# Pair products of a recommendation tower: two more wide column groups, row sums inside VectorE's stream, turns placed later

### What is the reference?

```python
p = emb_inputs[:, ROW]                       # ROW, COL: the 496 pairs
q = emb_inputs[:, COL]
kp = jnp.einsum('bpj,ipj->bpi', p, kernel)
outputs = jnp.sum(kp * q, axis=-1)           # z, 512 x 496
...
h = jnp.concatenate([z, dense_ctx], axis=1)
h = jnp.maximum(h @ W_top1 + b_top1, 0.0)
h = jnp.maximum(h @ W_top2 + b_top2, 0.0)
y = h @ W_top3
```

### What was edited?

The third wide group starts one stage earlier and so does the fifth, which turns four block products (two in stage 10, two in stage 14) into wide ones: 64 blocks, 4 diagonals and 56 wide ones (32 s, 15 g, 4 of a new kind w, 5 v). A "w" product is summed along the row by VectorE right behind its multiply (stages 10 to 12); the "v" ones, now five, still wait until after the last product. `PLAN` is written anew: the turns of stages 3, 6 to 9 and 11 stand behind one to three more products than before (that of stage 8 behind 30 in place of 27), those of stages 4 and 12 to 15 behind one to seven fewer (that of stage 15 seven). GpSimd's clearing of `z_shared` moves from one memset ahead of stage 8's gathers to eight small ones between stage 7's, and some counts of ScalarE's and GpSimd's orders follow.

```diff
-WIDE_GROUPS = ((4, 6), (6, 9), (8, 11), (10, 13), (12, 15))
+WIDE_GROUPS = ((4, 6), (6, 9), (8, 10), (10, 13), (12, 14))
-PLAN = ("f", "fb", "fbb", "bfdbb", "bfbbb", "bbfbbb", "bsbfbbs", "sbsbdfbbb", "sbbbsbfbb", "bssbsbsfbb",
-        "bgsbgsfbbbb", "sbgbsdssbfbbs", "bbbsgbggssfbb", "sbsggbsgbfbsbs", "bbbbsgbsvgsfvbg", "vdbbbsbbssgsgvgs")
+PLAN = ("f", "fb", "bbf", "fbbbd", "bfbbb", "bbbbfb", "sbbbsfb", "sbbdsbbbf", "bbsbbbsfb", "sbssbbsfbb",
+        "bsbsggbfwbsb", "dsbfsbwgsbbsb", "bwbgbbssfbswb", "bsggsbfgbgssbb", "bssvfvbsbbgsgsg", "dbgsbbbbsvggvsvg")
-QUARTERS_BEFORE = (0, 0, 0, 0, 0, 0, 0, 2, 10, 22, 29, 39, 56, 72, 85, 104)
+CLEARED = P // 2
+QUARTERS_BEFORE = (0, 0, 0, 0, 0, 0, 0, 4, 15, 20, 29, 39, 48, 68, 81, 94)
-CHUNKS_AFTER = ((9, 25), (14, 100))
-SHARED_AFTER = 112
-PIECES_BEFORE = (88, 88, 96, 96, 96, 104)
-BUFS = {"b": 8, "s": 3, "g": 4, "v": 7}
+CHUNKS_AFTER = ((9, 25), (15, 113))
+SHARED_AFTER = 102
+PIECES_BEFORE = (96, 96, 96, 96, 104)
+BUFS = {"b": 8, "s": 3, "g": 4, "w": 1, "v": 6}
...
             def gather(l, pieces):
                 if l in kept_in:
-                    if l == WIDE_LATE_K[0]:
+                    if l == WIDE_K[-1]:
                         pool.wait_ge(one_hots_used, n_small)
-                        nc.gpsimd.memset(z_shared_flat, 0.0).then_inc(z_shared_cleared, 1)
...
+                    if l == WIDE_K[-1]:
+                        nc.gpsimd.memset(z_shared_flat[:, CLEARED * piece:CLEARED * (piece + 1)],
+                                         0.0).then_inc(z_shared_cleared, 1)
...
+                    elif kind == "w":
+                        dve.wait_ge(dve_sums_made, 2 * (now_wides.index(old) + 1))
...
+            def row_sums(i):
+                _, l, q, g, _ = order[i]
+                dve.wait_ge(mults_made, mults_by[i])
+                rows = buf_of(i).rearrange("p (c j n d) -> p c j n d", c=2, j=2, d=D)
+                for j in (0, 1):
+                    step = wide_place(l, g, 1, 0)[1] - wide_place(l, g, 0, 0)[1]
+                    sums = wide_rows(l, g, 2 * q + j, 0, 0)[:, 0:2 * step].rearrange("p (c n) -> p c n", c=2)[:, :, 0:4]
+                    nc.vector.tensor_reduce(sums, rows[:, :, j, :, :], mybir.AxisListType.X,
+                                            ALU.add).then_inc(dve_sums_made, 1)
...
             for i in products:
                 product(i)
+                if i in now_wides:
+                    if i == now_wides[0]:
+                        dve.wait_ge(z_shared_cleared, 2 * BT)
+                    row_sums(i)
...
             for i in dve_wides:
...
+                row_sums(i)
...
             def turn_shared():
...
+                pe.wait_ge(dve_sums_made, 2 * in_shared(now_wides))
             def turn_rows():
...
-                pe.wait_ge(dve_sums_made, 2 * len(dve_wides))
+                pe.wait_ge(dve_sums_made, 2 * (len(now_wides) + len(dve_wides)))
```

More of the change, by code:

```diff
@@ L51 @@
 PSUM_BUFS = 3
-WIDE_GROUPS = ((4, 6), (6, 9), (8, 11), (10, 13), (12, 15))
+WIDE_GROUPS = ((4, 6), (6, 9), (8, 10), (10, 13), (12, 14))
 WIDE_K = (4, 5, 6, 7)
 WIDE_LATE_K = (8, 9, 10, 11)
-PLAN = ("f", "fb", "fbb", "bfdbb", "bfbbb", "bbfbbb", "bsbfbbs", "sbsbdfbbb", "sbbbsbfbb", "bssbsbsfbb",
-        "bgsbgsfbbbb", "sbgbsdssbfbbs", "bbbsgbggssfbb", "sbsggbsgbfbsbs", "bbbbsgbsvgsfvbg", "vdbbbsbbssgsgvgs")
+PLAN = ("f", "fb", "bbf", "fbbbd", "bfbbb", "bbbbfb", "sbbbsfb", "sbbdsbbbf", "bbsbbbsfb", "sbssbbsfbb",
+        "bsbsggfbwsb", "dsbfsbwgsbbsb", "bwbgbbssfbswb", "bsggsbfgbgssbb", "bssvfvbsbbgsgsg", "dbgsbbbbsvggvsvg")
 QUARTERS = 4
-QUARTERS_BEFORE = (0, 0, 0, 0, 0, 0, 0, 2, 10, 22, 29, 39, 56, 72, 85, 104)
-CHUNKS_AFTER = ((9, 25), (14, 100))
-SHARED_AFTER = 112
-PIECES_BEFORE = (88, 88, 96, 96, 96, 104)
-BUFS = {"b": 8, "s": 3, "g": 4, "v": 7}
+CLEARED = P // 2
[4 more added lines that the diff above has]
+BUFS = {"b": 8, "s": 3, "g": 4, "w": 1, "v": 6}
 MAIN_BUFS = 10
@@ L210, in build @@
     rows_by = {i: n + 1 for n, i in enumerate(act_wides)}
-    dve_wides = [i for i in wides if order[i][4] == "v"]
+    now_wides, dve_wides = [i for i in wides if order[i][4] == "w"], [i for i in wides if order[i][4] == "v"]
     pool_rows_by = {i: n + 1 for n, i in enumerate(pool_wides)}
@@ L217, in in_shared @@
     def in_shared(of):
-        return max(n + 1 for n, i in enumerate(of) if wide_place(order[i][1], order[i][3], 0, 0)[0] == SHARED)
+        return max(n for n, i in enumerate([None] + of) if not i or wide_place(order[i][1], order[i][3], 0, 0)[0] == SHARED)
     k_group_of = {n: g for g, (a, e) in enumerate(K_GROUPS) for n in range(a, e)}
@@ L277, in build @@
                 "g": [k_flat[:, at:at + 2 * B] for at in range(0, 2 * B * BUFS["g"], 2 * B)],
-                "v": [k_flat[:, at:at + 2 * B] for at in range(2 * B * BUFS["g"], 2 * B * (BUFS["g"] + BUFS["v"]), 2 * B)]}
+                "w": [k_flat[:, 2 * B * BUFS["g"]:2 * B * (BUFS["g"] + 1)]],
+                "v": [k_flat[:, at:at + 2 * B] for at in
+                      range(2 * B * (BUFS["g"] + 1), 2 * B * (BUFS["g"] + 1 + BUFS["v"]), 2 * B)]}
         assert all(order[i][1] > 8 for i in pool_wides) and 2 * B * BUFS["g"] <= BLOCKS.index((9, 0)) * P
+        assert all(order[i][1] > 9 for i in now_wides) and 2 * B * (BUFS["g"] + 1) <= BLOCKS.index((10, 0)) * P
         assert all(order[i][1] > 13 for i in dve_wides) and len(dve_wides) <= BUFS["v"]
-        assert 2 * B * (BUFS["g"] + BUFS["v"]) <= BLOCKS.index((14, 0)) * P
+        assert 2 * B * (BUFS["g"] + 1 + BUFS["v"]) <= BLOCKS.index((14, 0)) * P
         last_first = WIDE_GROUPS[-1][0]
@@ L480, in _ @@
                 if w == 0:
-                    pool.wait_ge(z_shared_cleared, 1)
+                    pool.wait_ge(z_shared_cleared, 2 * BT)
                 pool.wait_ge(mults_made, mults_by[i])
@@ L521, in row_sums @@
                 if quarter == 0:
-                    act.wait_ge(z_shared_cleared, 1)
+                    act.wait_ge(z_shared_cleared, 2 * BT)
                 rows = buf_of(i).rearrange("p (c j n d) -> p c j n d", c=2, j=2, d=D)
```

### Where does the old version spend its time?

The page is one execution under the profiler, slowest core; times in us unless marked ns, Lnnn a source line. Parts: engine busy times, 40 slices in busy tenths (PEclk is TensorE's granted clock), DMA queues, the critical chain, the costliest instruction groups (busy, mean ns, idle before and its releaser), DMA issues.

```text
span 212.0 us, 4425 instructions
## 1 busy us (share of the span) xinstructions
PE 203.3 (96%) x1290; PEld 100.7 (47%) x1290; DVE 170.1 (80%) x180; ACT 150.6 (71%) x1093; POOL 152.0 (72%) x216
## 2 busy tenths in 40 slices
PE   6979999969999999999999999999999999999994
PEld 5444442324344435546264456546346635654483
DVE  1899547766797897898988988999988998898143
ACT  2136521210589976899999999999999986999310
POOL 5777777777777777777778877987798988386000
PEclk9999999999999999999999999999999999999999
DMA  3999611115151615352211481101200100000000
GB/s 122 267 287 382 227 29 25 29 25 168 24 179 25 210 32 156 95 171 94 55 27 28 126 271 28 32 2 21 50 8 0 29 0 2 3 0 2 0 0 0
DMA packets 9599, 17.13 MB, mean 81 GB/s; under 512 B 3194, under 2 KB 3834, under 8 KB 9576
## 3 DMA queue, kind: packets, MB, share of 16 engines
q1 hardware_dynamic: 5974, 13.18, 20.3%
q0 software_dynamic: 3328, 3.41, 8.1%
q10 hardware_dynamic: 274, 0.27, 0.4%
HBM read 15.80 MB, written 0.00 MB: 75 GB/s over the span
## 4 chain that ended last, share of the span: by engine, by line
PE 67%; POOL 22%; issue 7%; DMA 2%; DVE 0%; DVEq 0%
PE slot L730 21%; PE slot L721 21%; POOL kept L463 15%; PE z_ps L752 11%; PE slot L771 7%; POOL gathered L463 4%; PE slot L821 3%; POOL early L463 3%; PE f_ps L708 2%; DMA early<-tbl,ids_sb 1%; PE slot L737 1%; DMA ids_sb<-ids 1%; PE f_ps L782 0%; POOL early L455 0%; DVE slot L667 0%
## 5 line engine op out<-in xcount | busy, mean ns | idle before, releaser
L624 DVE TENSOR_TENSOR prod<-slot,e_pair 128x1024 f32<-128x1024 f32 x68 | 80.3, 1217 | 17.7 <-PE slot L721 17.6
L525 ACT ACTIVATE prod<-prod 128x64 f32<-128x64 f32 x352 | 84.3, 248 | 13.4 <-DVE prod L619 13.4
L721 PE MATMUL slot<-e_pair,k_sb 64*128 64x512 f32 x272 | 68.7, 614 | 0.1
L525 ACT ACTIVATION_READ_ACCUMULATOR prod<-prod 128x1 f32 x352 | 68.4, 194 | 0.0
L730 PE MATMUL slot<-k_sb,e_pair 64*128 64x256 f32 x416 | 52.4, 386 | 0.0
L486 POOL TENSOR_TENSOR k_sb<-k_sb 128x512 f32<-128x512 f32 (+4 forms) x75 | 45.6, 608 | 8.2 <-DVE k_sb L619 3.4
L730 PEld LDWEIGHTS slot<-k_sb,e_pair 64*128 64x128 f32 x416 | 38.6, 186 | 22.8 <-DVE prod L624 8.9
L463 POOL DMA_INDIRECT gathered<-tbl,ids_sb x40 | 38.9, 972 | 13.1 <-issue 11.3
L525 ACT ACTIVATE early<-early 128x64 f32<-128x64 f32 x176 | 42.2, 248 | 1.4 <-DVE early L619 1.4
L463 POOL DMA_INDIRECT kept<-tbl,ids_sb x32 | 31.1, 972 | 9.8 <-issue 9.8
L463 POOL DMA_INDIRECT early<-tbl,ids_sb x32 | 30.3, 946 | 9.6 <-issue 9.6
(11 more groups left out here) (58 smaller groups left out, 141.0 us busy)
## 6 DMA issues: line engine op xcount, KB each, us to landing
early<-tbl SPq DMA_DIRECT2D x6, 240.0 KB
e_diag<-e_pair SPq DMA_DIRECT2D x8, 128.0 KB
early<-w SPq DMA_DIRECT2D x1, 1024.0 KB, 5.8
k_sb<-k_pairs SPq DMA_DIRECT2D x1, 960.0 KB
k_sb<-k_pairs SPq DMA_DIRECT2D x1, 896.0 KB, 5.6
k_sb<-k_pairs SPq DMA_DIRECT2D x1, 832.0 KB
k_sb<-k_pairs SPq DMA_DIRECT2D x2, 384.0 KB, 9.7
k_sb<-k_pairs SPq DMA_DIRECT2D x1, 768.0 KB, 4.4
```

The source lines that it names most:

```text
L525: last = nc.scalar.activation(rows[:, c, j, p, :], rows[:, c, j, p, :], ACT.Copy, accum_out=wide_rows(l, g, 2 * q + j, c, p)[:, 0:1])
L624: nc.vector.tensor_tensor(to.rearrange("p (f b) -> p f b", f=2), ps[:].rearrange("p (f b) -> p f b", f=2), other, ALU.mult).then_inc(mults ...
L721: last = nc.tensor.matmul(ps[:, f * B:(f + 1) * B], k_sb[rows, n, :], e_pair[rows, l, :], start=True, stop=True)
```

### What were the times without the change?

| what | value |
|---|---|
| time, median of 3 runs | 213.46 us (213.39 to 213.68) |
| profiled execution: its time, its span in the trace | 213.78 us, 212.0 us |
| TensorE (PE), busy | 203.3 us, 96% |
| VectorE (DVE), busy | 170.1 us, 80% |
| ScalarE (ACT), busy | 150.6 us, 71% |
| GpSimd (POOL), busy | 152.0 us, 72% |
| chain of waits that ended last | PE 67%, POOL 22%, issue 7%, DMA 2% |

### Faster or slower?

Run time went up by 0.67%.

| | before | after |
|---|---|---|
| time, median | 213.61 us (213.39 to 213.79, 6 runs) | 215.01 us (214.79 to 215.56, 6 runs) |
| ratio, 95% interval | | 1.0067 [1.0054, 1.0079] |
| profiled execution, its span | 213.78 us, 212.0 us | 214.82 us, 213.0 us |

A forecast was written before the change was run, and what follows sets the result against it. The prediction took TensorE to bound the kernel where the change acts, and summed 1.9 + 1.6 - 0.95 - 0.8 = about 1.7 us less; allowing a little for new waits, 212.0 us, with 210.3 to 214.1 us 8 times in 10.

The forecast's parts named there:

- TensorE bounds the kernel; eight sums fewer are 1.9 us: TensorE, busy every microsecond from 80 to 140 us, loses eight sums into z_ps, half in stage 10, half in 14: 1.9 us.
- TensorE's matmuls cost the same for a wide product as for a block: In the four products made wide, a wide product's own matmuls cost TensorE about a block's, so nothing comes back there.
- The sign: Eight sums fewer on TensorE, in stages 10 and 14, were to make the kernel faster, by 1.9 us.
- The early turn's 1.6 us wait is saved in full: Between 40 and 60 us, later turns of stages 6 to 9 put work before the gathered-rows wait, saving all 1.6 us.
- VectorE pays for four pairs of row sums: In stages 10 to 12, four pairs at 1.2 us add 4.8 us; 0.95 us of saving lost, about 0.8 more.
- The fifth pair of row sums at the end is free: At the end, the fifth v's 1.2 us fits into 2.2 us before the matmuls ahead of the turn needing it end.
- The way named for the other side: Turns still wait for GpSimd's gathers, keeping the 1.6 us; pairs hold up slots some 2 us: 215 us; slower had 0.21.

### Why was the prediction wrong?

The prediction was 212.0 us, 1.5 us faster; measured were 215.01 us against 213.61, 1.4 us slower. The main cause is VectorE's own stream: the four pairs of row sums that the change puts between its multiplies cost 1.7 us (213.27 us with them left out). The prediction had that price; what failed is what was to pay for it: the eight sums fewer gave 0.2 us in place of 1.9, the early turns 0.5 in place of 1.6.

- **"TensorE bounds the kernel; eight sums fewer are 1.9 us": this step failed, by 1.7 us.** The eight sums are 1.9 us of TensorE's busy time, but with VectorE's four pairs of row sums left out the trace from the first multiply of stage 10 to the add behind the last product is only 0.2 us shorter than before. VectorE's multiplies start every 1.13 us at best; 77 of them from stage 10 on are 87.2 of the 95.6 us before. TensorE works ahead into three PSUM slots, so about 1 us of a 1.85 us sum group passes while VectorE still has full slots, and only 0.84 us per group came through as idle time of VectorE. Before the change there were ten such waits from stage 10 on; without the row sums nine are left, and one of these is 1.27 us long and not 0.76, where a sum group stands one product behind the turn of `z_shared` (no run takes that one apart). That TensorE's matmuls cost the same for a wide product as for a block held: 0.86 us from one start to the next for either, in a place where TensorE runs without a pause (106.92, 107.78 and 108.64 us before). The sign was right too: with 3.4 us of extra sums in stages 10 to 12 the kernel before took all of it (217.04 us), and the changed kernel 1.4 us of it (216.38 us). Work added behind a wait counts in full, and work taken away only until the other engine is the later one.
- **How the profile misled.** A TensorE that is busy 20.00 of 20 us was read as one that never waits. In each 20 us from 80 to 140 us its weight loads were busy 9 to 11 us, and the list of waits before (us in total over the whole execution, times, longest) has them waiting for VectorE's multiplies:

```profile
PEld slot L721 <- DVE prod L624: 10.3, 21, 0.8
...
PEld slot L730 <- DVE prod L624: 8.9, 16, 0.8
```

  The Trainium skill, "Perfetto Trace Analysis", Identifying the Most-Contended Engine, says that matmul busy time is no good measure of how near TensorE is to its roofline (the most that it could do), since matmuls are pipelined, and has the busy share of LDWEIGHTS as one of the measures to use instead. The trace agrees: from 80 to 140 us TensorE stands at 100% by matmuls and at about half by weight loads, while VectorE, by its 1.13 us step, stood at 91% from stage 10 on. No share prices a single step, though: the extra sums before the change landed in full. And the page after still puts 90% of the chain that ended last on TensorE.
- **"The early turn's 1.6 us wait is saved in full": this step failed, by 1 us.** The wait for the gathered rows is gone, but VectorE reaches stage 10 only 0.57 us sooner, and the early order alone in the kernel before gave 0.3 us (213.34 us). Stage 2's products now wait 0.91 us for ScalarE's copy; putting the old order of stages 2 and 3 back gave nothing (214.74 us). With that order and fewer of ScalarE's row sums ahead of stage 7's copy the kernel took 214.91 us, and there the trace shows where a gain goes: VectorE began stage 7 1.4 us sooner than in the changed kernel, and TensorE lost it in one wait of 1.79 us for the copy of stage 8, which stands behind 60 row sums on ScalarE that start only when GpSimd has cleared their place, at 54.85 us. The changed kernel's own path fits: VectorE's first multiply is 0.80 us sooner than before at stage 7 (60.50 against 61.30 us), 0.59 us later at stage 8 (72.25 against 71.66) and 0.57 us sooner at stage 10; what stages 8 and 9 win back no run took apart. The prediction looked at the wait that ended last and not at the next one behind it.
- **"VectorE pays for four pairs of row sums": right in kind, and in size partly by luck.** A lost saving of 0.95 us in stage 10 and 0.8 us more, 1.75 in all, were put down for the four pairs; the traces with and without them differ by 1.75 us at the add behind the last product (190.75 against 189.00). The pieces differ, and two misses of about half a microsecond cancel. A pair lengthens a step by 1.33 us on average, not 1.2: 5.33 us in all, and not 4.8. Without the pairs stages 10 to 12 had 4.35 us of waits, of which the pairs filled 3.5 (0.84 us, a wait ahead of the first pair, stayed empty), where the sum, 4.8 less 1.75, had room for 3.05.
- **"The fifth pair of row sums at the end is free": right.** From the first matmul of the layers to the end it is 24.3 us in both kernels.
- **The way named for the other side** (the turns still wait for GpSimd's gathers, and the pairs hold up the slots: 215 us) came out in its time. Half of its mechanism did: the pairs hold up the multiplies. The early wait is no longer one for gathers, as it said, but one for ScalarE's copies.

Term by term, by the traces (the first two from the changed kernel with the pairs left out): early stages -0.5 us instead of -1.6, the eight sums -0.2 instead of -1.9, the pairs +1.75 as put down; together +1.0 us, the difference of the two profiled executions. The medians differ by 0.4 us more: the profiled execution of the kernel before lies 0.17 us above its median, that of the changed kernel 0.19 below.

### What carries over to other kernels?

Where two engines hand slots to each other, price a change by the steps of the engine that empties them: its back-to-back step times the count against the span tells how much idle time is there (here 8.4 of 95.6 us), and the wait that one piece of the feeding engine's work leaves (0.84 us behind a sum group of 1.85) is what taking that piece away can give. Work moved into an engine's stream costs its whole step less the waits it fills, so count those waits one by one, not as a share of busy time. When a wait is taken away, look for the next one behind it (here ScalarE's copies) before counting the wait as saved.

### What did the runs show of the hardware?

- Records of VectorE overlap: multiplies of 128x1024 fp32 out of PSUM last 1.22 us each and start every 1.13 us, so a saturated VectorE and one that waits are told apart by the distance of starts. The Trainium skill's "Vector Engine (DVE) Microarchitecture Reference", Measured stream behaviour on trn2, has, for integer streams, 1.0417 ns per column and about 75 ns per instruction; the estimate from it is 1.14 us for 1024 columns, and the trace agrees with 1.13.
- Repeating two of the eight tiles of a sum group lengthened it from 1.92 to 2.77 us: 0.85 us, nearer to a half than to a quarter of the group. The eight write four strips of 32 rows in turn, and two strips alone took about as long as four.
- GpSimd's eight memsets of 128x64 between gathers (0.17 us each) lengthened the step from one gather to the next from 1.25 to 1.28 us, 0.03 us each: they fall into the pause between two issues.
- In some executions TensorE's granted clock was lower for a while at the start. Stretches of the kernel after and of the run with the order of stages 2 and 3 put back (the clock is the third number from the right):

```profile
10.00:15.00 5.00, 3.26 (x30) 1.74 (x32) 5.00 (x11) 1.93 (x2) 4.09 (x4) 1.00 1.06 291
```

```profile
10.00:15.00 5.00, 3.22 (x18) 1.43 (x18) 5.00 (x10) 1.93 (x2) 3.89 (x4) 0.68 1.05 303
```

  The second is a mix of 1.2 and 2.4 GHz, and the 32 one-hot matmuls of that time took 5.28 in place of 3.65 us; TensorE had just waited 1.78 us for ScalarE, in both. VectorE's first multiply is then 1.4 us later (25.64 against 24.26 us). The kernel before with the extra sums had such a start too (0.70 in the same stretch), and VectorE, 1.38 us behind at its first multiply, was level again by stage 6: the wait for the gathered rows, 0.23 us there in place of 1.61, took it up. The changed kernel, without that wait, took 215.55 and 215.56 us in the two executions whose mean clock was lower (0.991), and 214.79 to 215.02 in the other four. With the old order of stages 2 and 3 in it there is no such split: 214.34 and 215.07 us at 0.992, 214.68 and 214.79 at 0.999 and 1.000.
